# The depthwise convolution of the first stage as part of its input projection

## The chip, the core and the metric

The kernel runs on one core of one Trainium2 chip. Its time is the device time of one launch in microseconds (us), the median of three runs. Beside it there is one execution taken by the hardware profiler, from which all rows below are.

## The reference

A small network of two layers works on four sequences of 1024 tokens of width 128. Each of its four parts gets a layer norm of the stream and adds its result to it: a selective state space block, a mixture of 16 experts, causal attention and a mixture of 8 experts. Only the first half of the first part is touched:

```python
h = rmsnorm(layernorm(x)) * norm_w                  # 4096 tokens x 128
xi, z = split(h @ in_proj_w.T)                      # 256 channels each
xi = silu(causal_conv(xi, conv_w, 4 taps) + conv_b) # every channel by itself
dt, B, C = split(xi @ x_proj_w.T)                   # 8, 16 and 16 columns
delta = softplus(dt @ dt_proj_w.T + dt_proj_b)      # 256 channels
# then the scan over time from delta, B, C and xi; its y is multiplied by silu(z)
```

The convolution is over the four tokens t-3 to t of the same sequence, with zeros ahead of the first.

## The kernel before

All activations are held turned: channels on the 128 partitions, tokens along the row. `mamba_prep` (lines 80 to 380) computes everything up to `delta`, `du = delta * u`, the rows of B and C, `u` (the convolved channels after silu) and `zs` (silu of z); `mamba_scan` follows behind a barrier of all engines, and the later parts behind further ones. Nothing outside `mamba_prep` and the host's layout of weights is touched.

`mamba_prep` works in 8 chunks of 512 tokens. It is a pipeline written out by hand: five engines run one program each, every program is a loop over g, and in step g each engine does its work for chunk a = g (mean, variance, norm factors), chunk f = g - 1 (normed tokens, input projection, z), chunk m = g - 2 (convolution, u) and chunk b = g - 3 (projections to B, C and delta). So there are 11 steps. An engine does its instructions strictly in the order of its program, so an instruction that waits holds all behind it.

In a full step the engines do, in this order:

- TensorE: mean of a (L202), the input projection of f, 4 products of 128x128 by 512 (L209), variance of a (L215), projection of u of b, 2 products (L223), projection of dt of b, 2 products (L230). Every float32 product is recorded as two matmuls.
- ScalarE: table load for logarithm and exponential (L239), square of a (L242), copy of the projected xi of f out of PSUM (L248), two logarithms and two exponentials of a (L253 to L260), copies of the dt rows and of the B and C rows of b (L265, L268), absolute value, exponential and logarithm for the softplus of b (L274, L279, L283), table load and silu of z of f (L287), silu of the convolved chunk m (L294).
- VectorE: normed tokens hT of f (L311), centring of a (L316), xn of f (L321), the three tokens carried over from the chunk before (L326, L329), convolution of m, 2 instructions with the last tap and the bias and 6 with the other taps (L337, L342), six instructions that cut the B and C rows of b in bfloat16 parts (L348 to L356), the positive part of the softplus (L362), delta (L366).
- GpSimd: residual of f (L374), du of b (L380).
- SyncE: the loads, then the stores of zs, u and the B and C rows.

PSUM has one buffer each for the mean (shared with the projection of u), the variance, the four blocks of the input projection and the two of the dt projection. The tokens hT are in one buffer.

Of the kernel before, what the change touches and what calls it, by code (L numbers as in the profile page):

```python
# [5 lines left out]
F32 = mybir.dt.float32  # L6
# [73 lines left out]
def mamba_prep(nc, xT, delta, du, bc_split, const, w, scratch):  # L80
# [5 lines left out]

    with Phase(nc, "prep") as ph:
# [5 lines left out]
        conv_w = ph.sb("conv_w", [P, NBLK, TAPS])  # L93
# [12 lines left out]
        xi = ph.sb("xi", [P, 2, NBLK, HALO + CH])  # L106
        cacc = ph.sb("cacc", [P, NBLK, CH])
# [31 lines left out]
        s_in = ph.sem("in_proj_done")  # L139
        s_xi = ph.sem("xi_copied")  # L140
        s_halo = ph.sem("halo_ready")
        s_cstep = ph.sem("conv_step")
# [18 lines left out]
        with ph.block() as block:  # L161

            @block.sync
            def _(sp):
                x_dram = w["x"]
                for dst, src in ((ones, w["ones_over_d"]), (w_in, w["in_proj"]), (norm_w, w["norm_w"]),
                                 (w_x, w["x_proj"]), (w_dt, w["dt_proj"]), (conv_w, w["conv_w"]),
                                 (conv_b, w["conv_b"]), (dt_b, w["dt_b"])):
                    sp.dma_start(dst[:], src).then_inc(s_w, 16)
                for g in range(NCH):  # L170
                    sp.dma_start(xT[:, g * CH:(g + 1) * CH], x_dram[:, g * CH:(g + 1) * CH]).then_inc(s_x[g], 16)
                for name in ("ident",) + SCAN_CONSTANTS:
                    sp.dma_start(const[name][:], w[name]).then_inc(s_const, 16)
                for g in range(NCH + 3):
                    for sem, chunk, stored, name, src in ((s_zs, g - 1, s_stz, "zs", zs), (s_u, g - 2, s_stu, "u", u)):
# [5 lines left out]
                    if g >= 3:  # L181
                        chunk, half = g - 3, (g - 3) % CPB
# [10 lines left out]
            def _(pe):  # L193
                pe.wait_ge(s_w, 16 * 8)
                pe.wait_ge(s_zero, 5)
                for g in range(NCH + 3):
                    a, f, b = g, g - 1, g - 3
                    if a < NCH:
                        pe.wait_ge(s_x[a], 16)
                        if b >= 1:  # L200
                            pe.wait_ge(s_split, 6 * b)
                        pe.matmul(p_mean[:], ones[:], xT[:, a * CH:(a + 1) * CH], start=True, stop=True).then_inc(s_mean, 1)  # L202
                    if 0 <= f < NCH:
                        pe.wait_ge(s_h, f + 1)
                        if f >= 1:
                            pe.wait_ge(s_xi, f)
                            pe.wait_ge(s_zs, f)
                        for n in range(2 * NBLK):
                            mm = pe.matmul(p_in[:, n], w_in[:, n * P:(n + 1) * P], hT[:], start=True, stop=True)  # L209
                        mm.then_inc(s_in, 1)  # L210
                    if a < NCH:
                        pe.wait_ge(s_sq, a + 1)
                        if a >= 1:
                            pe.wait_ge(s_lnv, 2 * a)
                        pe.matmul(p_var[:], ones[:], sq[:], start=True, stop=True).then_inc(s_var, 1)  # L215
                    if b >= 0:
                        pe.wait_ge(s_u, b + 1)
                        if a < NCH:
                            pe.wait_ge(s_xc, a + 1)
                        elif b >= 1:  # L220
                            pe.wait_ge(s_split, 6 * b)
                        for k in range(NBLK):
                            mm = pe.matmul(p_x[:], w_x[:, k], u[:, b % 2, k], start=(k == 0), stop=(k == NBLK - 1))  # L223
                        mm.then_inc(s_xp, 1)
                        pe.wait_ge(s_dtb, b + 1)
                        if b >= 1:
                            pe.wait_ge(s_abs, b)
                            pe.wait_ge(s_maxd, b)
                        for k in range(NBLK):
# [2079 lines left out]
```

## Time and profile before

| | us |
|---|---|
| median of three runs | 1983.33 (1983.24 to 1988.78) |
| profiled execution, its own time | 1981.44 |
| its span, first to last instruction | 1979.6 |
| the touched stage, start of the span to the first instruction of the scan | 173.8 |

The span is what the profile's times are counted from and to; the execution's own time is 1.8 us more. "Busy" is the time in which an engine works on instructions; a wait is shown as idle time with the instruction that ended it.

### The profile page before, as it was taken

To read this page: it belongs to the slowest core of one execution; us is meant where nothing else is said; L and a number is where in the kernel's file an instruction comes from. 1 tells how busy PE (TensorE), PEld (TensorE's weight loads), DVE (VectorE), ACT (ScalarE), POOL (GpSimd) and SP (SyncE) were. 2 spreads that over 40 slices of the span, in tenths; PEclk is the share of its full clock that TensorE was granted. 3 is DMA by queue.
4 is the path that set the end of the run, shared out by engine and by line. 5 is a ranking of instruction groups with operands and counts; after the bars stand their busy time and mean duration, and the time that the engine had idled before them with its cause. 6 is when DMAs were issued, how large, how long until landed. Compare 5 with 4: busy or idle time off the path is not lost. (4 is left out here: it accounts for less than half of the span.)

```text
span 1979.6 us, 26734 instructions
## 1 busy us (share of the span) xinstructions
PE 1586.2 (80%) x9845; PEld 921.8 (47%) x9867; DVE 1378.5 (70%) x1719; ACT 1228.8 (62%) x2290; POOL 536.0 (27%) x368
## 2 busy tenths in 40 slices
PE   5655889898886329799668888888887769999997
PEld 2222444444434214498333333333332348888886
DVE  4885998989864563375588777877772358676765
ACT  5764997989844002254436676776777428788885
POOL 0222887878761007577000000000000000000000
PEclk8886999999996559899869999999999769999999
DMA  3113545465515101253291101111000023111101
GB/s 101 68 68 136 213 170 213 170 213 175 207 62 185 40 20 53 78 170 120 79 288 34 34 18 35 20 33 34 18 19 2 1 98 125 46 54 43 53 12 43
DMA packets 94370, 175.64 MB, mean 89 GB/s; under 512 B 15258, under 2 KB 51354, under 8 KB 92570
## 3 DMA queue, kind: packets, MB, share of 16 engines
q1 hardware_dynamic: 87586, 163.95, 25.8%
q0 software_dynamic: 6656, 10.00, 1.6%
q8 instruction: 78, 1.28, 0.3%
q14 instruction: 50, 0.41, 0.1%
HBM read 130.52 MB, written 42.89 MB: 88 GB/s over the span
## 5 line engine op out<-in xcount | busy, mean ns | idle before, releaser
L1717 ACT ACTIVATE attn_prob<-attn_p_s 128x512 f32<-128x512 f32 (+3 forms) x768 | 334.1, 489 | 174.5 <-PE attn_p_s L1585 102.1
L1781 DVE TENSOR_REDUCE attn_mx<-attn_p_m 128x2 f32<-128x1024 f32 (+2 forms) x320 | 345.3, 1114 | 76.0 <-PE attn_p_m L1613 40.2
L668 POOL TENSOR_TENSOR scan_hc<-scan_h,scan_c_bc 128x1024 f32<-128x1024 f32 x128 | 299.1, 2360 | 89.2 <-DVE scan_h L641 89.1
L641 DVE TENSOR_TENSOR_SCAN scan_h<-scan_decay,scan_p_b 128x1024 f32<-128x1024 f32 x128 | 284.2, 2269 | 2.3 <-POOL scan_hc L668 1.2
L547 PE MATMUL scan_p_y<-scan_hc,main_ident 128*128 128x512 f32 x512 | 251.1, 614 | 40.5 <-POOL scan_hc L668 29.9
L2120 DVE TENSOR_TENSOR experts_gl<-experts_g,experts_gh 128x1024 fp32r<-128x1024 f32 x128 | 156.5, 1223 | 102.7 <-ACT experts_gh L2098 102.7
L587 ACT ACTIVATE scan_dub_t<-scan_du_t,scan_b_t 128x128 f32<-128x128 f32 x640 | 195.2, 388 | 38.6 <-PE scan_p_b L514 38.4
L2094 ACT ACTIVATE experts_g<-experts_p_h,later_b 128x1024 f32<-128x1024 f32 x128 | 143.3, 1120 | 70.6 <-PE experts_p_h L2066 70.6
L1632 PE MATMUL attn_p_s<-attn_qs,attn_ks 51*128 51x512 bf16 (+3 forms) x768 | 130.2, 335 | 62.3 <-ACT attn_prob L1717 60.4
L1806 POOL DMA_DIRECT2D attn_qs<-attn_mt x64 | 35.8, 565 | 531.3 <-DVE attn_mt L1768 531.3
L1649 PE MATMUL attn_p_o<-attn_prob,attn_vp 128*9 128x512 f32 (+3 forms) x1536 | 161.0, 493 | 0.0
L1613 PE MATMUL attn_p_m<-attn_ks,attn_qs 48*128 48x512 bf16 (+3 forms) x768 | 130.6, 344 | 32.9 <-DVE attn_mx L1781 25.9
L547 PEld LDWEIGHTS scan_p_y<-scan_hc,main_ident 128*128 128x128 f32 x512 | 89.5, 192 | 128.2 <-issue 62.5
L576 ACT ACTIVATE scan_decay<-mamba_delta,scan_a_neg 128x1024 f32<-128x1024 f32 x128 | 141.2, 1136 | 0.6 <-DVE scan_h L641 0.5
L2098 ACT ACTIVATE experts_gh<-experts_g 128x1024 fp32r<-128x1024 f32 x128 | 136.0, 1062 | 4.1
L1632 PEld LDWEIGHTS attn_p_s<-attn_qs,attn_ks 51*128 51x128 bf16 x768 | 37.2, 93 | 189.0 <-ACT attn_prob L1717 158.4
L1372 POOL DMA_INDIRECT slots_scratch<-moe_rows,moe_put x64 | 62.1, 970 | 135.1 <-POOLq L55 115.9
L514 PEld LDWEIGHTS scan_p_b<-main_ident,scan_dub_t 128*128 128x128 f32 x640 | 75.4, 142 | 42.0 <-issue 37.0
L630 DVE TENSOR_TENSOR scan_p_b<-mamba_du,scan_p_b 128x1024 f32<-128x1024 f32 x48 | 58.8, 1227 | 43.1 <-PE scan_p_b L506 43.1
L2066 PE MATMUL experts_p_h<-experts_xh,experts_wh 128*128 128x512 f32 x256 | 79.9, 394 | 11.0 <-DVE experts_wl L2106 11.0
L1380 POOL DMA_INDIRECT y_scratch<-experts_yr,experts_xr x80 | 78.0, 975 | 39.2 <-issue 22.9
L514 PE MATMUL scan_p_b<-main_ident,scan_dub_t 128*128 128x128 f32 x640 | 84.0, 275 | 1.1 <-DVE scan_h L641 1.1
(291 smaller groups left out, 2970.7 us busy)
## 6 DMA issues: line engine op xcount, KB each, us to landing
scan_c_bc<-bc_scratch SPq DMA_DIRECT2D x128, 512.0 KB, 4.0
experts_share<-wt_scratch SPq DMA_DIRECT2D x32, 512.0 KB, 3.7
kx_scratch<-attn_parts SPq DMA_DIRECT2D x24, 256.0 KB, 4.9
qx_scratch<-attn_parts SPq DMA_DIRECT2D x24, 256.0 KB, 5.0
attn_ks<-kx_scratch SPq DMA_DIRECT2D x32, 192.0 KB, 4.0
attn_qs<-qx_scratch SPq DMA_DIRECT2D x64, 96.0 KB, 4.1
slots_scratch<-router_fill SPq DMA_DIRECT2D x4, 1320.0 KB, 9.0
experts_xr<-slots_scratch SPq DMA_DIRECT2D x16, 330.0 KB, 3.1
```

The lines of the kernel that those rows point to most:

```text
L514: mm = pe.transpose(p_b[:, slot, q * P:(q + 1) * P], dub_t[:, z % 2, q], ident[:])
L547: mm = pe.matmul(p_y[:, c * CH:(c + 1) * CH], ident[:], hc[:, n % SLOTS, c * CH:(c + 1) * CH], start=(s == 0), stop=(s == STATE - 1))
L576: act.activation(decay[:, n % DECAYS], delta[:, b, blk], ACT.Exp, scale=a_neg[:, blk, s:s + 1]).then_inc(s_dec, 1)
L587: ins = act.activation(dub_t[:, z % 2, q], du_t[:, b % 2, blk, q], ACT.Copy, scale=b_t[:, b, q, s:s + 1])
L641: dve.tensor_tensor_scan(h[:, n % SLOTS], decay[:, n % DECAYS], p_b[:, slot], 0.0, ALU.mult, ALU.add).then_inc(s_scan, 1)
L668: pool.tensor_tensor(hc[:, n % SLOTS], h[:, n % SLOTS], c_bc[:, n % CRING], ALU.mult).then_inc(s_hc, 1)
L1632: mm = pe.matmul(p_s[:, (e + g) % 3, 0:CH - q0], ks[s][rows, hp, kt * P:(kt + 1) * P], qs[s][rows, half, hp, q0:CH], start=True, stop=not ...
L1649: mm = pe.matmul(p_o[32 * h:32 * h + VW, q0:CH], vp[:, b, kt, n * GH + h], prob[:, (u * NST + t) % RING, h, 0:CH - q0], start=t in half_st ...
L1717: act.activation(prob[:, n % RING, h, 0:CH - q0], p_s[:, e % 3, 0:CH - q0], ACT.Exp, scale=SCALE).then_inc(s_exp, 1)
L1781: dve.tensor_reduce(mx[:, c, :, pairs[0]:pairs[0] + n, qt:qt + 1], p_m[:, x, :, 0:n * wd].rearrange("p g (h w) -> p g h w", h=n), AX.X, AL ...
L2094: act.activation(g[:, t % 2], p_h[:, t % 2], ACT.Gelu_apprx_tanh, bias=b1[:, n % EXP1, m:m + 1]).then_inc(s_g, 1)
L2120: dve.tensor_tensor(gl[:, t % RING], g[:, t % 2], gh[:, t % RING].bitcast(F32), ALU.subtract).then_inc(s_lo, 1)
```

## The change

The convolution has no instructions of its own any more. For each of the four taps j the 256 rows of the projection that give xi are multiplied by the channel's tap j (on GpSimd, once, ahead of the loop), and xi after the convolution is the sum over j of these weights times the tokens shifted by j - 3. The shift is an offset in the row of tokens, which keeps the last three tokens of the chunk before ahead of its own. Weights and tokens are cut in a high and a low part of type float32r, and each product is done as three: high by high, low by high, high by low. The sum is kept in PSUM. So xi of a chunk takes 2 blocks x 4 taps x 3 = 24 products and z takes 2 x 3 = 6, where the two took 4 float32 products. The silu reads PSUM and adds the bias, one instruction for each block. The stage m is dropped: u of chunk f is made in the step of its projection, b is g - 2, and there are 10 steps. In VectorE's program the centring of a is ahead of hT of f; behind hT there are three more instructions, the high part, the carried tokens and the low part. In TensorE's program the order is mean, z, variance, first block of xi, projection of u, second block of xi, projection of dt. The taps come as a broadcast of one row of 4 KB to all partitions, the last of the 8 loads on which every engine waits, ahead of the loads of x. Functions `mean` and `variance`, not shown, hold the products that stood in the loop.

```diff
@@ -84,13 +84,15 @@
 
 
 
+    F32R = mybir.dt.float32r
     with Phase(nc, "prep") as ph:
         ones = const["ones_over_d"]
         w_in = ph.sb("w_in", [P, 2 * INNER])
         w_x = ph.sb("w_x", [P, NBLK, P])
         w_dt = ph.sb("w_dt", [P, NBLK * P])
         norm_w = ph.sb("norm_w", [P, 1])
-        conv_w = ph.sb("conv_w", [P, NBLK, TAPS])
+        taps = ph.sb("taps", [P, TAPS, INNER])
+        w_cut = ph.sb("w_cut", [P, 2, TAPS + 1, INNER], F32R)
         conv_b = ph.sb("conv_b", [P, NBLK])
         dt_b = ph.sb("dt_b", [P, NBLK])
         eps = ph.sb("eps", [P, 1])
...
@@ -103,8 +105,7 @@
-        xi = ph.sb("xi", [P, 2, NBLK, HALO + CH])
-        cacc = ph.sb("cacc", [P, NBLK, CH])
+        h_cut = ph.sb("h_cut", [P, 2, 2, HALO + CH], F32R)
...
@@ -164,22 +169,23 @@
             def _(sp):
                 x_dram = w["x"]
                 for dst, src in ((ones, w["ones_over_d"]), (w_in, w["in_proj"]), (norm_w, w["norm_w"]),
-                                 (w_x, w["x_proj"]), (w_dt, w["dt_proj"]), (conv_w, w["conv_w"]),
+                                 (w_x, w["x_proj"]), (w_dt, w["dt_proj"]),
                                  (conv_b, w["conv_b"]), (dt_b, w["dt_b"])):
                     sp.dma_start(dst[:], src).then_inc(s_w, 16)
+                sp.dma_start(taps[:].rearrange("p j c -> p (j c)"), w["taps"].to_broadcast([P, TAPS * INNER])).then_inc(s_w, 16)
...
-                for g in range(NCH + 3):
-                    for sem, chunk, stored, name, src in ((s_zs, g - 1, s_stz, "zs", zs), (s_u, g - 2, s_stu, "u", u)):
+                for g in range(NCH + 2):
+                    for sem, chunk, stored, name, src in ((s_zs, g - 1, s_stz, "zs", zs), (s_u, g - 1, s_stu, "u", u)):
                         if 0 <= chunk < NCH:
                             half = chunk % CPB
                             sp.wait_ge(sem, chunk + 1)
                             sp.dma_start(scratch[name][chunk // CPB, :, :, half * CH:(half + 1) * CH],
                                          src[:, chunk % 2]).then_inc(stored[chunk % 2], 16)
-                    if g >= 3:
-                        chunk, half = g - 3, (g - 3) % CPB
+                    if g >= 2:
+                        chunk, half = g - 2, (g - 2) % CPB
                         sp.wait_ge(s_crow, chunk + 1)
                         sp.dma_start(scratch["bc"][chunk // CPB, :, half * CH:(half + 1) * CH],
                                      crow[:, chunk % 2]).then_inc(s_stc[chunk % 2], 16)
...
@@ -191,61 +197,92 @@
             @block.tensor
             def _(pe):
...
+
+                def products(out, pairs):
+                    last = 3 * len(pairs) - 1
+                    for i, (j, n, moving) in enumerate(pairs):
+                        for k, (x, y) in enumerate(((0, 0), (1, 0), (0, 1))):
+                            mm = pe.matmul(out, w_cut[:, x, j, n * P:(n + 1) * P], moving[y], start=(3 * i + k == 0), stop=(3 * i + k == last))
+                    return mm
+
+                def tokens(f, j):
+                    return [h_cut[:, f % 2, x, j:j + CH] for x in range(2)]
+
+                def project_z(f):
+                    if f == 0:
+                        pe.wait_ge(s_wc, 1)
+                    pe.wait_ge(s_hc, f + 1)
+                    if f >= 1:
+                        pe.wait_ge(s_zs, f)
+                    for n in range(NBLK):
+                        mm = products(p_in[:, NBLK + n], [(TAPS, n, tokens(f, HALO))])
+                    mm.then_inc(s_z, 1)
+
+                def convolve(f, n):
+                    pe.wait_ge(s_halo, f + 1)
+                    if f >= 1:
+                        pe.wait_ge(s_u, f)
+                    products(p_in[:, n], [(j, n, tokens(f, j)) for j in range(TAPS)]).then_inc(s_in, 1)
+
+                def project_x(b):
+                    pe.wait_ge(s_u, b + 1)
+                    if b + 2 < NCH:
+                        pe.wait_ge(s_xc, b + 3)
+                    elif b >= 1:
+                        pe.wait_ge(s_split, 6 * b)
+                    for k in range(NBLK):
+                        mm = pe.matmul(p_x[:], w_x[:, k], u[:, b % 2, k], start=(k == 0), stop=(k == NBLK - 1))
+                    mm.then_inc(s_xp, 1)
+
+                def project_dt(b):
+                    pe.wait_ge(s_dtb, b + 1)
+                    if b >= 1:
+                        pe.wait_ge(s_abs, b)
+                        pe.wait_ge(s_maxd, b)
+                    for k in range(NBLK):
+                        mm = pe.matmul(p_dt[:, k], w_dt[:, k * P:(k + 1) * P], dtb[:], start=True, stop=True)
+                    mm.then_inc(s_dt, 1)
+
                 pe.wait_ge(s_w, 16 * 8)
+                pe.wait_ge(s_zero, 4)
+                for g in range(NCH + 2):
+                    a, f, b = g, g - 1, g - 2
                     if a < NCH:
+                        mean(a)
                     if 0 <= f < NCH:
+                        project_z(f)
                     if a < NCH:
+                        variance(a)
+                    if 0 <= f < NCH:
+                        convolve(f, 0)
                     if b >= 0:
+                        project_x(b)
+                    if 0 <= f < NCH:
+                        convolve(f, 1)
+                    if b >= 0:
+                        project_dt(b)
 
             @block.scalar
             def _(act):
                 act.wait_ge(s_w, 16 * 8)
-                act.wait_ge(s_zero, 5)
-                for g in range(NCH + 3):
-                    a, f, m, b = g, g - 1, g - 2, g - 3
+                act.wait_ge(s_zero, 4)
+                for g in range(NCH + 2):
+                    a, f, b = g, g - 1, g - 2
                     act.preload_act_table_set(LN_AND_EXP)
                     if a < NCH:
                         act.wait_ge(s_xc, a + 1)
                         act.activation(sq[:], xc[:, a % 2], ACT.Square).then_inc(s_sq, 1)
-                    if 0 <= f < NCH:
-                        act.wait_ge(s_in, f + 1)
-                        act.wait_ge(s_halo, f + 1)
-                        if f >= 2:
-                            act.wait_ge(s_cstep, 8 * (f - 1))
-                        act.activation(xi[:, f % 2, :, HALO:], p_in[:, 0:NBLK], ACT.Copy).then_inc(s_xi, 1)
...
@@ -282,65 +319,59 @@
                             act.wait_ge(s_delta, b)
                         act.activation(lnd[:], expd[:], ACT.Ln, bias=1.0).then_inc(s_ln, 1)
                     if 0 <= f < NCH:
+                        act.wait_ge(s_z, f + 1)
                         if f >= 2:
                             act.wait_ge(s_stz[f % 2], 16 * (f // 2))
                         act.activation(zs[:, f % 2], p_in[:, NBLK:], ACT.Silu).then_inc(s_zs, 1)
...
+                        if f >= 2:
+                            act.wait_ge(s_stu[f % 2], 16 * (f // 2))
+                            act.wait_ge(s_du, f - 1)
+                            act.wait_ge(s_xp, f - 1)
+                        for n in range(NBLK):
+                            act.wait_ge(s_in, f * NBLK + n + 1)
+                            ins = act.activation(u[:, f % 2, n], p_in[:, n], ACT.Silu, bias=conv_b[:, n:n + 1])
+                        ins.then_inc(s_u, 1)
 
             @block.vector
             def _(dve):
                 dve.memset(dtb[:], 0.0).then_inc(s_zero, 1)
                 dve.memset(bc_split[:].bitcast(mybir.dt.uint32), 0).then_inc(s_zero, 1)
-                dve.memset(xi[:], 0.0).then_inc(s_zero, 1)
                 dve.memset(eps[:], EPS).then_inc(s_zero, 1)
                 dve.memset(eps2[:], EPS * EPS).then_inc(s_zero, 1)
                 dve.wait_ge(s_w, 16 * 8)
-                dve.wait_ge(s_zero, 5)
-                for g in range(NCH + 3):
-                    a, f, m, b = g, g - 1, g - 2, g - 3
-                    if 0 <= f < NCH:
-                        dve.wait_ge(s_rms, f + 1)
-                        if f >= 1:
-                            dve.wait_ge(s_in, f)
-                        dve.scalar_tensor_tensor(hT[:], xc[:, f % 2], norm_w[:], rms[:, f % 2], ALU.mult, ALU.mult).then_inc(s_h, 1)
+                dve.wait_ge(s_zero, 4)
+                for g in range(NCH + 2):
+                    a, f, b = g, g - 1, g - 2
                     if a < NCH:
                         dve.wait_ge(s_mean, a + 1)
                         if a >= 2:
                             dve.wait_ge(s_xn, a - 1)
                         dve.tensor_tensor(xc[:, a % 2], xT[:, a * CH:(a + 1) * CH], p_mean[:], ALU.subtract).then_inc(s_xc, 1)
+                    if g == 0:
+                        dve.wait_ge(s_taps, TAPS)
+                        dve.tensor_copy(w_cut[:, 0, 0:TAPS], taps[:]).then_inc(s_wh, 1)
+                        dve.tensor_copy(w_cut[:, 0, TAPS], w_in[:, INNER:]).then_inc(s_wh, 1)
+                        dve.wait_ge(s_wh, 2)
+                        dve.tensor_tensor(w_cut[:, 1, 0:TAPS], taps[:], w_cut[:, 0, 0:TAPS].bitcast(F32), ALU.subtract)
+                        dve.tensor_tensor(w_cut[:, 1, TAPS], w_in[:, INNER:], w_cut[:, 0, TAPS].bitcast(F32), ALU.subtract).then_inc(s_wc, 1)
                     if 0 <= f < NCH:
+                        dve.wait_ge(s_rms, f + 1)
+                        dve.scalar_tensor_tensor(hT[:], xc[:, f % 2], norm_w[:], rms[:, f % 2], ALU.mult, ALU.mult).then_inc(s_h, 1)
+                        if f >= 2:
+                            dve.wait_ge(s_in, (f - 1) * NBLK)
+                        dve.wait_ge(s_h, f + 1)
+                        dve.tensor_copy(h_cut[:, f % 2, 0, HALO:], hT[:]).then_inc(s_hh, 1)
+                        if f % CPB == 0:
+                            dve.memset(h_cut[:, f % 2, :, 0:HALO].bitcast(F32), 0.0).then_inc(s_halo, 1)
+                        else:
+                            dve.wait_ge(s_hc, f)
+                            dve.tensor_copy(h_cut[:, f % 2, :, 0:HALO], h_cut[:, (f + 1) % 2, :, CH:CH + HALO]).then_inc(s_halo, 1)
+                        dve.wait_ge(s_hh, f + 1)
+                        dve.tensor_tensor(h_cut[:, f % 2, 1, HALO:], hT[:], h_cut[:, f % 2, 0, HALO:].bitcast(F32), ALU.subtract).then_inc(s_hc, 1)
                         dve.wait_ge(s_rstd, f + 1)
                         if f >= 1:
                             dve.wait_ge(s_res, f)
                         dve.tensor_tensor(xn[:], xc[:, f % 2], rstd[:, f % 2], ALU.mult).then_inc(s_xn, 1)
-
...
                     if b >= 0:
 
                         tok = slice(b * CH, (b + 1) * CH)
...
@@ -367,13 +398,16 @@
 
             @block.gpsimd
             def _(pool):
-                for g in range(1, NCH + 3):
+                pool.wait_ge(s_w, 16 * 8)
+                for j in range(TAPS):
+                    pool.tensor_tensor(taps[:, j], taps[:, j], w_in[:, 0:INNER], ALU.mult).then_inc(s_taps, 1)
+                for g in range(1, NCH + 2):
                     if g - 1 < NCH:
                         tok = slice((g - 1) * CH, g * CH)
                         pool.wait_ge(s_xn, g)
                         pool.tensor_tensor(xT[:, tok], xT[:, tok], xn[:], ALU.add).then_inc(s_res, 1)
-                    if g >= 3:
-                        b = g - 3
+                    if g >= 2:
+                        b = g - 2
                         seq, seg = b // CPB, slice(b % CPB * CH, (b % CPB + 1) * CH)
                         pool.wait_ge(s_delta, b + 1)
                         pool.wait_ge(s_u, b + 1)
...
@@ -2196,7 +2230,7 @@
-    out["conv_w"] = blocks(i["L0_attn_conv_w"])
+    out["taps"] = c(i["L0_attn_conv_w"].T.reshape(1, TAPS * INNER))
```

## Rows read from the trace of the kernel before

**Rows 1.** The page: chain that ended last, shares of the span by engine
```profile
PE 17%; DVE 0%; ACT 0%; DMA 0%; issue 0%
```

**Rows 2.** Stretches of the stage: us, busy time of each engine, granted clock, DMA
```profile
56.20:73.50 17.30, 10.93 (x20) 4.20 (x20) 14.78 (x22) 12.98 (x17) 4.37 (x2) 0.90 0.18 65
107.90:126.70 18.80, 11.28 (x18) 4.37 (x18) 14.77 (x23) 13.04 (x17) 4.31 (x2) 0.79 0.16 59
```

**Rows 3.** Order of time, one step: start us, us, instruction, [idle before, releaser]
```profile
57.48 5.28 PE L209 MATMUL prep_p_in<-prep_hT,prep_w_in 128*128 128x512 f32 x8 [3.14 <-ACT prep_zs L287]
62.79 1.02 ACT L248 ACTIVATE prep_xi<-prep_p_in 128x1024 f32<-128x1024 f32 x1 [2.57 <-PE prep_p_in L209]
63.45 1.88 PE L223 MATMUL prep_p_mean<-prep_u,prep_w_x 128*128 128x512 f32 x4
66.90 1.98 PE L230 MATMUL prep_p_dt<-prep_dtb,prep_w_dt 128*128 128x512 f32 x4 [1.57 <-ACT prep_dtb L265]
...
68.92 1.26 ACT L274 ACTIVATE prep_absd<-prep_p_dt,prep_dt_b 128x512 f32<-128x512 f32 x2 [1.46 <-PE prep_p_dt L230]
71.31 1.06 ACT L283 ACTIVATE prep_lnd<-prep_expd 128x1024 f32<-128x1024 f32 x1
72.38 1.28 ACT L287 ACT_TABLE_LOAD   x1
72.39 1.23 DVE L366 TENSOR_TENSOR mamba_delta<-prep_maxd,prep_lnd 128x1024 f32<-128x1024 f32 x1 [0.49 <-ACT prep_lnd L283]
73.53 0.75 DVE L311 SCALAR_TENSOR_TENSOR prep_hT<-prep_xc,prep_norm_w,prep_rms 128x512 f32<-128x512 f32 x1
73.67 1.02 ACT L287 ACTIVATE prep_zs<-prep_p_in 128x1024 f32<-128x1024 f32 x1
73.70 2.80 POOL L380 TENSOR_TENSOR mamba_du<-mamba_delta,prep_u 128x1024 f32<-128x1024 f32 x1 [12.36 <-DVE mamba_delta L366]
74.80 2.25 DVE L321 TENSOR_TENSOR prep_xn<-prep_xc,prep_rstd 128x512 f32<-128x512 f32 x1
```

**Rows 4.** Granted clock around the projection's start, columns as in rows 2
```profile
57.40:60.90 3.50, 3.42 (x5) 1.53 (x6) 3.50 (x5) 2.79 (x3) 2.87 (x2) 0.53 0.67 256
60.90:71.70 10.80, 7.51 (x17) 2.67 (x15) 8.78 (x15) 7.22 (x11) 0.44 (x1) 1.00 0.06 21
109.20:115.40 6.20, 6.20 (x8) 2.59 (x9) 6.20 (x9) 2.71 (x3) 3.16 (x2) 0.51 0.49 180
```

**Rows 5.** Order of time, last experts stage: float32r products (cold, warm), a cast
```profile
1610.74 0.69 DVE L2112 CAST experts_xh<-later_lnT 128x1024 fp32r<-128x1024 f32 x1 [4.60 <-PEq L55]
1617.40 1.05 PE L2066 MATMUL experts_p_h<-experts_xh,experts_wl 128*128 128x512 f32 x2
1618.26 1.06 PE L2066 MATMUL experts_p_h<-experts_xl,experts_wh 128*128 128x512 f32 x2
...
1961.96 0.62 PE L2066 MATMUL experts_p_h<-experts_xh,experts_wh 128*128 128x512 f32 x2
1962.41 0.61 PE L2066 MATMUL experts_p_h<-experts_xh,experts_wl 128*128 128x512 f32 x2
```

**Rows 6.** Order of time, the first steps
```profile
7.55 2.05 PE L202 MATMUL prep_p_mean<-main_xT,main_ones_over_d 128*128 128x512 f32 x2 [7.55 <-DMA main_xT<-x_dram]
15.22 0.75 DVE L311 SCALAR_TENSOR_TENSOR prep_hT<-prep_xc,prep_norm_w,prep_rms 128x512 f32<-128x512 f32 x1 [4.79 <-ACT prep_rms L259]
55.03 1.23 DVE L366 TENSOR_TENSOR mamba_delta<-prep_maxd,prep_lnd 128x1024 f32<-128x1024 f32 x1 [0.49 <-ACT prep_lnd L283]
```

**Rows 7.** DMA issues of the first 20 us: KB each, median us to landing
```profile
mamba_sel<-sel_dram SPq DMA_DIRECT2D x1, 512.0 KB, 5.2
```

**Rows 8.** Order of time, the last two steps
```profile
157.39 3.78 PE L223 MATMUL prep_p_mean<-prep_u,prep_w_x 128*128 128x512 f32 x4 [5.90 <-ACT prep_u L294]
169.14 1.22 DVE L366 TENSOR_TENSOR mamba_delta<-prep_maxd,prep_lnd 128x1024 f32<-128x1024 f32 x1 [0.76 <-ACT prep_lnd L283]
170.44 2.34 POOL L380 TENSOR_TENSOR mamba_du<-mamba_delta,prep_u 128x1024 f32<-128x1024 f32 x1 [11.79 <-DVE mamba_delta L366]
```

More of the change, by code:

```diff
@@ L138, in mamba_prep @@
         s_h = ph.sem("h_ready")
-        s_in = ph.sem("in_proj_done")
-        s_xi = ph.sem("xi_copied")
+        s_in = ph.sem("block_convolved")
+        s_taps = ph.sem("taps_applied")
+        s_wh = ph.sem("weights_high")
+        s_wc = ph.sem("weights_cut")
         s_halo = ph.sem("halo_ready")
-        s_cstep = ph.sem("conv_step")
+        s_hh = ph.sem("tokens_high")
+        s_hc = ph.sem("tokens_cut")
+        s_z = ph.sem("z_projected")
         s_u = ph.sem("u_ready")
@@ L193, in _, with mean, variance @@
             def _(pe):
+                def mean(a):
+                    pe.wait_ge(s_x[a], 16)
+                    if a >= 3:
+                        pe.wait_ge(s_split, 6 * (a - 2))
+                    pe.matmul(p_mean[:], ones[:], xT[:, a * CH:(a + 1) * CH], start=True, stop=True).then_inc(s_mean, 1)
+                def variance(a):
+                    pe.wait_ge(s_sq, a + 1)
+                    if a >= 1:
+                        pe.wait_ge(s_lnv, 2 * a)
+                    pe.matmul(p_var[:], ones[:], sq[:], start=True, stop=True).then_inc(s_var, 1)
@@ L194, in _ @@
                 pe.wait_ge(s_w, 16 * 8)
-                pe.wait_ge(s_zero, 5)
-                for g in range(NCH + 3):
-                    a, f, b = g, g - 1, g - 3
+                pe.wait_ge(s_zero, 4)
+                for g in range(NCH + 2):
+                    a, f, b = g, g - 1, g - 2
                     if a < NCH:
[L199 to L202, printed above, removed]
+                        mean(a)
@@ L203, in _ @@
                     if 0 <= f < NCH:
-                        pe.wait_ge(s_h, f + 1)
-                        if f >= 1:
[L206 to L210, printed above, removed]
+                        project_z(f)
                     if a < NCH:
-                        pe.wait_ge(s_sq, a + 1)
@@ L213, in _ @@
-                        if a >= 1:
-                            pe.wait_ge(s_lnv, 2 * a)
-                        pe.matmul(p_var[:], ones[:], sq[:], start=True, stop=True).then_inc(s_var, 1)
+                        variance(a)
+                    if 0 <= f < NCH:
+                        convolve(f, 0)
                     if b >= 0:
[L217 to L229, printed above, removed]
-                            mm = pe.matmul(p_dt[:, k], w_dt[:, k * P:(k + 1) * P], dtb[:], start=True, stop=True)
```

30 lines of the change are left out of this document (removed).

## The prediction

> **What bounds the kernel now.** I read the page first, then the stage's stretches, then the order of time in it. The chain that ended last is all TensorE of the last experts stage [rows 1] and says nothing of this change; but every stage ends at a barrier, so the touched stage, 173.8 us of the 1979.6, counts in full by its own chain. In the stretches [rows 2] no engine of it is full: in a step of 17.3 us VectorE is busy 14.8, ScalarE 13.0, TensorE 10.9, GpSimd 4.4. A step is bound by a chain through them, and the order of time [rows 3] shows it. TensorE's projection waits 3.14 us for the silu of z (57.48), the copy of xi waits 2.57 for the projection (62.79), the four logarithms and exponentials and the copy of the dt rows follow, the dt projection waits for that copy (66.90), the softplus on ScalarE for the dt projection (68.92) until 72.37, then table load and silu of z, and round again. VectorE's convolution lies beside this chain, in none of its links. The stretches are cut at starts of hT, so their lengths are the step: 17.3 us, and 18.8 for a later one [rows 2].
>
> **What goes.** VectorE loses 8 instructions of 512 elements a chunk, which at hT's 0.75 [rows 3] are at most 6 us of 14.8, beside the chain: worth nothing by themselves. ScalarE's copy of xi, 1.02 us, is on the chain. TensorE's projection by 8 records, 5.28 us, is on it too. One step of the loop goes.
>
> **What comes on TensorE.** A float32r product of 512 columns starts 0.43 us after the last at the low clock (1617.40 to 1618.26 for two) and 0.227 at the high one (1961.96 to 1962.41 for two) [rows 5]; a float32 record takes 0.854 and 0.427 (4 records of 1.88 us with the last one's tail [rows 3], 3.78 at the low clock [rows 8]). So at the high clock the three products in parts, 0.68, cost less than one float32 product, 0.85: z gets 1.36 instead of 1.71. But xi takes 24 products, 5.45 us, instead of 1.71. Its order matters more: z, variance, first block, projection of u, second block, dt projection stand in one queue, and the dt projection, which the softplus waits for, is last. In a full step that is 30 x 0.227 + 10 records x 0.427 = 6.81 + 4.27 = 11.08 us in a row. All the others' waits in it are covered: the norm factors (62.79 to 66.90 less the copy, some 3.2 us [rows 3]) end inside first block and projection of u (2.72 + 1.71), the copy of the dt rows inside the second block (2.72). If that cover were gone, each costs its overhang, under 1 us.
>
 With a tail of 0.17 and 0.04 to ScalarE, TensorE's part is 13.3.
>
> **What comes ahead of it.** z of f waits for the low part of the tokens, and VectorE's program has delta of the chunk before, then centring, hT, high part, carried tokens, low part. From the end of the logarithm: delta until du starts, 72.37 to 73.70, 1.33. Then GpSimd's du, 2.34 alone [rows 8]. hT reads two SBUF tiles as xn does, and xn, issued at 74.80 within a du of 2.80 us, took 2.25 where hT took 0.75, and ended just behind it; du took 2.80 where hT had started 0.17 us ahead of it (73.53, 73.70), 2.34 where none had [rows 3, 8]. In the new order du starts first, as the centring stands between, so I let hT wait for its end: 3.67, then hT 0.75, high part 0.42 (half of 0.69 for 1024 elements [rows 5] and overhead; between 0.35 and 0.69), carried tokens 0.12, low part 0.69 (delta's 1.23 is for 1024 elements): z starts 5.7 us behind the logarithm. The nearest other bound is that hT runs inside du and only the cast waits: 0.7 less.
> The Trainium skill ("SBUF — State Buffer", section "SBUF: two separate sides") says that a VectorE instruction with two SBUF inputs and a GpSimd instruction that reads SBUF take one shared pair of ports, whichever starts first, for its whole length. The trace agrees for xn (2.25 us). By this rule hT waits (the 5.7 us here); without it the step is 0.7 shorter and the stage some 4 us.
>
> **The sum of a step.** 5.7 + 13.3 + softplus 3.45 (68.92 to 72.37) = 22.4 us against 17.3.
>
> **The ends of the stage.** Head: the broadcast of the taps, 512 KB, comes ahead of x; the one such load took 5.2 us to land among others [rows 7], between 0 and 4 us of it show at the first mean; I take 2 (twice the size of a chunk of x). GpSimd's four multiplications of 256 elements are about one du (2.3 to 2.8 us), VectorE's cut of the weights 2.7 (0.69 + 0.3 + 1.23 + 0.4); both lie beside square, variance and norm factors of chunk 0, 7.67 us from mean to hT (7.55 to 15.22 [rows 6]); without that cover they cost up to 2. So hT of chunk 0 is at 17.2, z at 19.1; z, variance and 24 products 7.66 + 2.0 and the mean 1.0 give 29.8; centring to low part 2.7, 32.5; then a full burst 13.3 and softplus 3.45: the first delta starts at 49.3 where it was 55.03 [rows 6]: 5.7 won, as a step is missing. Then five full periods, 5 x 22.4 = 112.0 (deltas 1 to 5), the sixth without a variance, 21.5. Tail: load 1.28, silu of z 0.92, two silus of u 1.2, and from the projection of u to delta as now at the low clock, 157.39 to 169.14 = 11.75 [rows 8], 15.2 in all. The last delta starts at 49.3 + 112.0 + 21.5 + 15.2 = 198.0 instead of 169.14; du and the barrier behind it are as before. That is +29 us. The SyncE stores of u come a step earlier behind those of zs, one queue, 0.5 us each: nothing waits for them. Stages behind the barrier are the same.
> The profiled execution would go from 1981.4 (span 1979.6 and 1.8 around it) to 2010.3; the median shown is 1.9 above it, so I predict 2012 us.
>
> **Own range of this case.** Low stretches of 3.4 us (7 bursts x 0.3), hT inside du (6 x 0.7), a head 2 us better: -8. Low stretches of 6.1 us (7 x 1.05) and 2 us more for the load: +9. So 2004 to 2021.
>
> **Rivals.**
> *The clock stays up.* A burst of 13 us instead of 10.8 in three pieces might keep 2.4 GHz through the gap. A step is then 20.4, the head 4 less: 45.3 + 102 + 19.5 + 15.2 = 182, +13, 1996 us. Against it: a gap of 3.1 us lost the clock already [rows 3, 4], and the new one is longer.
> *Faster: TensorE's added work is hidden.* If z were cut and ready while the softplus runs and the 24 products filled TensorE's idle time, the chain would be ScalarE's: load 1.28, silus 2.1, load 1.28, square 0.6 (half a silu), variance 1.0, norm factors and dt rows 3.2, dt projection 2.0, softplus 3.45 = 15.0. Then 49.3 + 75 + 10.8 + 15.2 = 150.3, -19, 1964 us. For it: TensorE has 6.4 idle us a step [rows 2] and a step goes. Against it: the written order of the queues. It decides from a step of 17.6 us: 49.3 + 5p + (p - 0.85) + 15.2 = 169.1.
> *Dearer products.* No row shows float32r products that read tokens shifted by single elements, or sums of 12 of them. If each took the low clock's 0.43 us, by reading or because the clock stays down, a step is 30 x 0.2 = 6 longer, +40 with the head: 2052 us. Against it: the unshifted ones of rows 5.
> *The change doesn't do what it says* would be VectorE no lighter: its three new instructions, 1.2 us, against the convolution's 8 exclude it.
>
> **How the numbers follow.** Forecast 0.73, clock up 0.09, hidden work 0.10 (of it 0.02 within 0.3%, about what a measurement of this kernel can tell from no change), dearer products 0.08. Slower 0.73 + 0.09 + 0.08 = 0.90, same 0.02, faster 0.08. The range goes from the clock's case, 1996, to somewhat above the forecast's own end, 2024.
>
> **What would show it.** Right: z starts some 5.7 us behind each logarithm, with hT idle or long until du ends; from z to the end of the dt projection 13 us without a gap; softplus waits for the dt projection alone; deltas 22.4 us apart; first delta near 49, last near 198. Wrong: deltas under 18 us apart, or a dt projection that waits for ScalarE; a granted clock of 1.00 at the start of z; products over 0.23 us apart at 1.00; hT that ends inside du.

## The result

The changed kernel takes 2016.19 us (median of 4 runs, 2014.04 to 2018.20) against 1983.28 of the kernel before: the ratio is 1.0162, 95% interval 1.0136 to 1.0188, 33 us slower. The prediction was 2012, with a range of 1996 to 2024.

Its span is 2012.2 us where it was 1979.6. VectorE's first instruction of the scan stage starts at 205.35 instead of 174.87, so 30.5 of the 32.6 us are in the touched stage. The code behind it is the same; the offset is 30.2 us where attention's row maxima begin and 33.3 at the norm behind attention. Runs of one kernel differ by more than those 3 us.

The stretches of the profile after: one step, the start of TensorE's burst, the gap, the start of the next burst (columns as in [rows 2]):

```profile
50.00:72.90 22.90, 14.90 (x42) 9.23 (x42) 10.17 (x16) 12.30 (x17) 3.62 (x2) 0.79 0.13 50
54.30:57.80 3.50, 3.45 (x7) 2.48 (x8) 0.59 (x1) 0.00 (x0) 1.27 (x1) 0.50 0.24 91
69.30:77.20 7.90, 0.00 (x0) 0.00 (x0) 6.72 (x9) 7.76 (x9) 2.34 (x1) 0.74 0.26 99
77.20:81.30 4.10, 4.01 (x9) 2.82 (x9) 0.64 (x2) 0.00 (x0) 1.28 (x1) 0.50 0.22 85
```

A step takes 22.9 us instead of 17.3. VectorE's busy time in it fell from 14.8 to 10.2 and TensorE's rose from 10.9 to 14.9. No engine is full, before as after, so a step is still bound by a chain. The same step in order of time, the answer to [rows 3]:

```profile
48.84 1.23 DVE L397 TENSOR_TENSOR mamba_delta<-prep_maxd,prep_lnd 128x1024 f32<-128x1024 f32 x1 [0.76 <-ACT prep_lnd L320]
50.15 2.34 POOL L414 TENSOR_TENSOR mamba_du<-mamba_delta,prep_u 128x1024 f32<-128x1024 f32 x1 [14.47 <-DVE mamba_delta L397]
50.58 2.46 DVE L359 SCALAR_TENSOR_TENSOR prep_hT<-prep_xc,prep_norm_w,prep_rms 128x512 f32<-128x512 f32 x1
53.14 0.43 DVE L363 CAST prep_h_cut<-prep_hT 128x512 fp32r<-128x512 f32 x1
53.60 0.69 DVE L370 TENSOR_TENSOR prep_h_cut<-prep_hT,prep_h_cut 128x512 fp32r<-128x512 f32 x1
54.35 2.93 PE L216 MATMUL prep_p_in<-prep_h_cut,prep_w_cut 128*128 128x512 f32 x6 [8.05 <-DVE prep_h_cut L370]
57.08 1.91 PE L210 MATMUL prep_p_var<-prep_sq,main_ones_over_d 128*128 128x512 f32 x2
58.00 4.06 PE L216 MATMUL prep_p_in<-prep_h_cut,prep_w_cut 128*128 128x512 f32 x12
61.89 1.88 PE L245 MATMUL prep_p_mean<-prep_u,prep_w_x 128*128 128x512 f32 x4
63.21 3.35 PE L216 MATMUL prep_p_in<-prep_h_cut,prep_w_cut 128*128 128x512 f32 x12
66.40 1.88 PE L254 MATMUL prep_p_dt<-prep_dtb,prep_w_dt 128*128 128x512 f32 x4
68.31 1.26 ACT L311 ACTIVATE prep_absd<-prep_p_dt,prep_dt_b 128x512 f32<-128x512 f32 x2 [3.30 <-PE prep_p_dt L254]
70.69 1.06 ACT L320 ACTIVATE prep_lnd<-prep_expd 128x1024 f32<-128x1024 f32 x1
71.78 1.23 DVE L397 TENSOR_TENSOR mamba_delta<-prep_maxd,prep_lnd 128x1024 f32<-128x1024 f32 x1 [0.76 <-ACT prep_lnd L320]
```

The idle times in brackets say what bounds it: the burst waits 8.05 us for the cut tokens, the burst itself has no wait in it, and the softplus waits 3.30 us for the dt projection at its end. hT, 0.75 us of work, lasts 2.46 here: it starts 0.4 us into du and ends 0.5 us behind it (53.04 against 52.49). The eight deltas start at 48.84, 71.78, 95.14, 117.11, 140.02, 163.40, 184.33 and 199.59.

The head, the answer to [rows 6], and the tail, to [rows 8]:

```profile
10.48 2.05 PE L204 MATMUL prep_p_mean<-main_xT,main_ones_over_d 128*128 128x512 f32 x2 [10.48 <-DMA main_xT<-x_dram]
20.58 1.85 PE L216 MATMUL prep_p_in<-prep_h_cut,prep_w_cut 128*128 128x512 f32 x6 [2.73 <-DVE prep_h_cut L370]
33.77 1.68 PE L216 MATMUL prep_p_in<-prep_h_cut,prep_w_cut 128*128 128x512 f32 x6 [2.63 <-DVE prep_h_cut L370]
43.45 1.88 PE L254 MATMUL prep_p_dt<-prep_dtb,prep_w_dt 128*128 128x512 f32 x4
...
187.84 3.78 PE L245 MATMUL prep_p_mean<-prep_u,prep_w_x 128*128 128x512 f32 x4 [7.02 <-ACT prep_u L332]
199.59 1.23 DVE L397 TENSOR_TENSOR mamba_delta<-prep_maxd,prep_lnd 128x1024 f32<-128x1024 f32 x1 [0.76 <-ACT prep_lnd L320]
```

The first mean is 2.9 us later, for the taps' load; the bursts of the first two steps start at the high clock or near it (six products in 1.85 and 1.68 us, where the step above has 2.93).

### The profile page after: what moved, and what is told of

It is laid out like the page before. It is cut to its first block and busy times, and to the rows that moved or that the text cites. A ratio compares the mean times of both kernels' runs of the same rounds, so it can differ in the third digit from the quotient of the medians.

```text
span 2012.2 us, 27067 instructions
## 1 busy us (share of the span) xinstructions
PE 1613.9 (80%) x10043; PEld 959.5 (48%) x10043; DVE 1347.3 (67%) x1674; ACT 1220.5 (61%) x2288; POOL 534.8 (27%) x372
## 5 line engine op out<-in xcount | busy, mean ns | idle before, releaser
L216 PE MATMUL prep_p_in<-prep_h_cut,prep_w_cut 128*128 128x512 f32 x240 | 78.6, 482 | 54.2 <-DVE prep_h_cut L370 54.2
L216 PEld LDWEIGHTS prep_p_in<-prep_h_cut,prep_w_cut 128*128 128x128 f32 x240 | 52.6, 223 | 81.8 <-DVE prep_h_cut L370 57.3
```

## The experiments

The theory: a step is the sum of three pieces in a row. They are the 5.5 us from the logarithm to z, TensorE's whole queue from z to the dt projection (the burst), and the softplus. The rivals: the added products cost wherever they stand; or they lie beside waits that set the step. "Deltas" are the starts of VectorE's delta instruction, one for each chunk, and a step is the time from one to the next. Each run was timed beside the kernel before (1983.4 to 1984.6 us in the three groups). All but two are edits of the changed kernel; those two, of the kernel before, say so.

**The changed kernel again.**

> The changed kernel again, as the mark for the runs beside it: 2016 us, deltas 22.9 us apart, the first at 48.8 and the last at 199.6 in the profile.

2018.99 us (ratio 1.0175, 1.0143 to 1.0207); deltas from 50.26 to 201.09, 22.9 apart. So the slowdown repeats, with 3 us between two sets of runs.

**du behind the cut.**

```diff
                         pool.wait_ge(s_delta, b + 1)
+                        if g < NCH:
+                            pool.wait_ge(s_hc, g + 1)
                         pool.wait_ge(s_u, b + 1)
```

> GpSimd's du of a chunk waits until VectorE has cut the next chunk's tokens, nothing else changes. If du's hold on the shared side of SBUF is what stretches hT from 0.75 to 2.46 us, and z's start is on the chain of each full step, then hT takes 0.75 again, z starts 3.9 us behind the logarithm instead of 5.6, and six steps are 1.7 us shorter: 10 us less than the changed kernel, 2006. Rival: hT is long for another reason, or z's start isn't what the step waits for: within 2 us of the changed kernel.

2001.66 us (1.0090, 1.0056 to 1.0124), 15 to 17 less than the changed kernel, where 10 was expected. From its order of time:

```profile
69.99 1.23 DVE L397 TENSOR_TENSOR mamba_delta<-prep_maxd,prep_lnd 128x1024 f32<-128x1024 f32 x1 [0.76 <-ACT prep_lnd L320]
71.73 0.75 DVE L359 SCALAR_TENSOR_TENSOR prep_hT<-prep_xc,prep_norm_w,prep_rms 128x512 f32<-128x512 f32 x1
73.79 2.50 PE L216 MATMUL prep_p_in<-prep_h_cut,prep_w_cut 128*128 128x512 f32 x5 [6.33 <-DVE prep_h_cut L370]
73.87 2.71 POOL L416 TENSOR_TENSOR mamba_du<-mamba_delta,prep_u 128x1024 f32<-128x1024 f32 x1 [16.48 <-issue]
```

hT is 0.75 again and z starts 3.8 us behind the logarithm, as expected: one added wait on GpSimd makes VectorE faster, and nothing else was changed, so du is what stretched hT. The steps are 20.4 us, 2.4 shorter and not 1.7: the burst takes 20.4 - 3.8 - 3.5 = 13.1 us instead of 13.9 on average, as its stretch at the low clock is shorter too.

**The dt projection first.**

```diff
                         variance(a)
+                    if b >= 0:
+                        project_x(b)
+                        project_dt(b)
                     if 0 <= f < NCH:
                         convolve(f, 0)
-                    if b >= 0:
-                        project_x(b)
-                    if 0 <= f < NCH:
                         convolve(f, 1)
-                    if b >= 0:
-                        project_dt(b)
```

> TensorE does both projections of chunk b ahead of the 24 products of chunk f instead of between and behind them; the same work. Theory (the order of TensorE's queue is the loss, since the softplus waits for the dt projection at its end): 5.6 to z, then z 1.36, variance 0.85, projection of u 1.71, wait for the dt rows 0.65, dt 1.71, low clock 2.0, softplus 3.5 = 17.5 us a step instead of 22.9; six steps, 32 us less than the changed kernel, 1984, about the kernel before. Rival (TensorE's added work costs as such, wherever it stands): 2016, deltas still 22.9 apart.

1978.31 us (0.9969, 0.9953 to 0.9984): 38 to 41 us less than the changed kernel by order alone, and 6 under the kernel before. The start of z in an early step, then a late step:

```profile
69.78 2.93 PE L216 MATMUL prep_p_in<-prep_h_cut,prep_w_cut 128*128 128x512 f32 x6 [2.70 <-DVE prep_h_cut L368]
...
104.85 1.66 PE L216 MATMUL prep_p_in<-prep_h_cut,prep_w_cut 128*128 128x512 f32 x6 [2.70 <-DVE prep_h_cut L368]
107.20 1.88 PE L245 MATMUL prep_p_mean<-prep_u,prep_w_x 128*128 128x512 f32 x4
110.60 1.99 PE L254 MATMUL prep_p_dt<-prep_dtb,prep_w_dt 128*128 128x512 f32 x4 [1.52 <-ACT prep_dtb L300]
112.62 1.27 ACT L309 ACTIVATE prep_absd<-prep_p_dt,prep_dt_b 128x512 f32<-128x512 f32 x2 [1.46 <-PE prep_p_dt L254]
```

The same products run, beside the softplus, and fill the gap ahead of z: TensorE waits 2.70 us there, not 8.05. The first two full steps take 18.4 and 18.2 us; z is slow in them (2.28 and 2.93 us for six products). The next three take 16.9, with z at the high clock (1.64 to 1.66). The wait ahead of z is 2.70 us in all five, so its length alone does not say at which clock z starts. The expected 17.5, with the low clock in every step, lies between. The rival that the products cost as such, wherever they stand, is out.

**Without the low parts** of the convolution, 8 products a chunk for 24.

```diff
-                products(p_in[:, n], [(j, n, tokens(f, j)) for j in range(TAPS)]).then_inc(s_in, 1)
+                products(p_in[:, n], [(j, n, tokens(f, j)) for j in range(TAPS)], ((0, 0),)).then_inc(s_in, 1)
```

> The convolution's products of low parts are left out (8 products a chunk instead of 24), so xi is less exact; z keeps its three. Theory: 16 products of 0.227 us a chunk are on the chain in every step, 3.6 us, 8 chunks, 29 us less than the changed kernel, 1987; a little more where some ran at the low clock. Rival (the step is set by waits and latencies, the products lie beside them): within 5 us of the changed kernel.

1984.92 us (1.0010, 0.9990 to 1.0029), 31 to 34 less where 29 was expected; steps of 18.2 and 19.3 us in turn, 4.1 less on average. 16 products at the high clock are 3.7. So in the written order the products are paid in full: the rival of waits that hide them is out.

**Tokens a step early.** VectorE's lines from hT to the low part move behind the split of B and C and work on chunk a.

```diff
+                    if a < NCH:
+                        cut_tokens(a)
+                    if b >= 0:
                         seq, half = b // CPB, b % CPB
                         dve.wait_ge(s_abs, b + 1)
```

> VectorE makes and cuts the tokens of chunk a in step a, ahead of the positive part of the softplus, so that they are there when the next step begins; TensorE's order is the changed one. Theory: z no longer waits for delta, du and hT. It starts when the silu of z has read PSUM, 2.3 us behind the logarithm, and the variance when the square is there, 5.3 us; then 24 products 5.45, projections 3.4, variance 0.85, softplus 3.5 and up to 2 of low clock: 19 to 20.5 us a step instead of 22.9, six steps, 15 to 23 less than the changed kernel, 1993 to 2001. Rival (the queue's order alone counts, the start of z is covered by other waits): 2016.

1994.93 us (1.0060, 1.0040 to 1.0080), inside the expected 1993 to 2001; steps of 20.4.

```profile
68.23 2.90 PE L216 MATMUL prep_p_in<-prep_h_cut,prep_w_cut 128*128 128x512 f32 x6 [4.98 <-ACT prep_zs L325]
71.23 2.08 PE L210 MATMUL prep_p_var<-prep_sq,main_ones_over_d 128*128 128x512 f32 x2
```

z now waits 4.98 us, for the silu that reads its PSUM, and still starts at the low clock (2.90 us).

**Both edits.** The dt projection first and the tokens a step early.

> Tokens cut a step early and both projections ahead of the 24 products. Theory: ScalarE's list becomes the chain: load 1.28, silus 2.1, load 1.28, square 0.6, variance 1.0, norm factors 2.5, dt rows 0.6, dt projection 2.0, softplus 3.5 = 15 us a step. Stage some 150 us instead of 204: 1965. It is the faster case of the prediction's rivals, now with an order that allows it. Rival (TensorE's work as such holds the step): TensorE has 11.1 us of work at the high clock and 22 at the low one, so 15 would not be reached if the clock stays low: 1990 or more.

1959.78 us (0.9872, 0.9841 to 0.9902), steps of 15.3 us at a granted clock of 1.00. The two edits gave 38 to 41 and 21 to 24 us alone and 56 to 59 together, close to their sum: they shorten different pieces.

**The best order** of those tried. Besides, ScalarE copies the dt rows and the B and C rows right behind the square, and TensorE does the projection of u ahead of the variance. TensorE's part, against the run with both edits:

```diff
                         project_z(f)
+                    if b >= 0:
+                        project_x(b)
                     if a < NCH:
                         variance(a)
                     if b >= 0:
-                        project_x(b)
                         project_dt(b)
```

> As the run before, and the dt rows and the B and C rows are copied by ScalarE ahead of the norm factors, the projection of u is ahead of the variance on TensorE: the dt projection lies beside the norm factors. Theory: 12.6 to 13.5 us a step, with 11.1 us of TensorE's work in it, so that its clock stays high; stage 135 to 140 us, 1950 to 1955. Rival: the step stays at 15 because VectorE's cuts (split of B and C, then tokens, then positive part) are in the way of delta: 1965.

1944.37 us (0.9798, 0.9765 to 0.9830), 2% faster than the kernel before, with steps of 12.8 us. The time is below the expected 1950 to 1955. Its order of time, and the stretch of one step:

```profile
68.37 1.67 PE L216 MATMUL prep_p_in<-prep_h_cut,prep_w_cut 128*128 128x512 f32 x6 [0.36 <-ACT prep_zs L324]
71.80 0.59 ACT L289 ACTIVATE prep_dtb<-prep_p_mean 8x512 f32<-8x512 f32 x1 [0.47 <-PE prep_p_mean L245]
72.45 1.97 PE L254 MATMUL prep_p_dt<-prep_dtb,prep_w_dt 128*128 128x512 f32 x4
73.86 6.13 PE L216 MATMUL prep_p_in<-prep_h_cut,prep_w_cut 128*128 128x512 f32 x24
```

```profile
66.60:79.50 12.90, 12.54 (x44) 7.85 (x43) 10.16 (x16) 12.17 (x17) 3.67 (x2) 1.00 0.22 86
```

TensorE and ScalarE wait less than half a microsecond at a time, each for the other, and both are near full, 12.5 and 12.2 of 12.9 us. Such a step is bound by what these two engines have to do, no longer by waits.

**TensorE kept busy.** 30 products into the variance's PSUM, overwritten afterwards, ahead of each z.

```diff
+                def keep_busy(f):
+                    pe.wait_ge(s_lnv, 2 * f + 2)
+                    for i in range(FILL_N):
+                        pe.matmul(p_var[:], w_cut[:, 0, 0, 0:P], w_cut[:, 0, i % 2:i % 2 + 2].rearrange("p j c -> p (j c)"), start=True, stop=True)
...
+                    if 2 <= f < NCH:
+                        keep_busy(f)
```

> The changed kernel with 30 float32r products of 512 columns ahead of each z from chunk 2 on, into the variance's PSUM, where they are overwritten; they fill the 8 us in which TensorE waits (6.8 us at the high clock). Theory: the granted clock is high at the start of z, each burst is 1.7 to 3 us shorter, six bursts, 10 to 18 us less than the changed kernel, 1998 to 2006. Rival (the low clock is not a matter of the gap ahead of z, or the products delay z): 2016 or more.

2002.19 us (1.0089, 1.0058 to 1.0120), steps of 20.6 instead of 22.9.

```profile
65.79 7.38 PE L226 MATMUL prep_p_var<-prep_w_cut 128*128 128x512 f32 x30
74.46 1.67 PE L217 MATMUL prep_p_in<-prep_h_cut,prep_w_cut 128*128 128x512 f32 x6 [1.30 <-DVE prep_h_cut L378]
```

```profile
68.90:89.50 20.60, 19.30 (x73) 13.38 (x72) 10.28 (x15) 12.34 (x16) 3.69 (x2) 1.00 0.15 56
```

More work on TensorE, 14 to 17 us less time. z starts as late behind the logarithm as in the changed kernel (5.6 us), and the granted clock is 1.00 throughout the step, so the 2.3 us a step are the price of the low clock. The Trainium skill ("TensorE: Matmul & The Clock Gate", section "What's actually happening") says that the low level is the default and that activity releases it; the trace agrees, 0.79 in the changed kernel's step and 1.00 here.

**The kernel before with one tap.** The six instructions at L342 are left out, so the result is not that of the network; only the time counts.

```diff
-                        for j in range(HALO):
-                            for k in range(NBLK):
-                                dve.wait_ge(s_cstep, 8 * m + 2 * j + k + 1)
-                                dve.scalar_tensor_tensor(cacc[:, k], xi[:, m % 2, k, j:j + CH], conv_w[:, k, j:j + 1],
-                                                         cacc[:, k], ALU.mult, ALU.add).then_inc(s_cstep, 1)
```

> The kernel before without the six VectorE instructions of a chunk for the other three taps (they are left out; the tap with the bias stays). Theory: VectorE's convolution lies beside the chain, so taking 4 of its 5 us a chunk off it gives nothing in a full step; within 3 us of the kernel before. Rival (part of the convolution is on the chain): up to 8 x 4 = 32 us less.

1984.03 us, ratio 1.0000 (0.9981 to 1.0019). Six of the eight instructions that the change takes off VectorE are worth nothing in the order of before.

**The kernel before in a better order.** Tokens of a in step a; TensorE: mean, u, variance, dt, input projection; xi copied next to the silus; dt rows ahead of the norm factors.

```diff
                             mm = pe.matmul(p_dt[:, k], w_dt[:, k * P:(k + 1) * P], dtb[:], start=True, stop=True)
                         mm.then_inc(s_dt, 1)
+                    if 0 <= f < NCH:
+                        pe.wait_ge(s_h, f + 1)
...
+                            mm = pe.matmul(p_in[:, n], w_in[:, n * P:(n + 1) * P], hT[:], start=True, stop=True)
```

> The kernel before, all its work and its 11 steps kept, in the order that helped the changed one: tokens hT of chunk a in step a, both projections of b and the variance ahead of the input projection of f, its copy out of PSUM next to the silus, dt rows copied ahead of the norm factors. Theory: ScalarE's list is the chain as in the best run, plus the copy of xi, 1.0 us: 13.8 us a step, and VectorE with 12.4 us of work beside it; 14 x 5 + 12 + 9 + 12 and a head of 48: 151 to 158 us for the stage instead of 173.8, 1961 to 1968 us. That would put the fold itself at some 20 us of gain once the order is right. Rival (VectorE, with its convolution, bounds the step in this order): 16 us a step, 1975.

1973.43 us (0.9950, 0.9934 to 0.9966), with full steps of 15.2 to 15.4 us. The theory's 13.8 us a step was wrong; the rival's 16 and 1975 are near. One step, the stretch of it and VectorE and GpSimd in order of time:

```profile
83.77:98.98 15.21, 10.87 (x20) 4.14 (x20) 14.97 (x21) 13.12 (x17) 3.93 (x2) 0.89 0.21 74
```

```profile
83.77 1.23 DVE L367 TENSOR_TENSOR mamba_delta<-prep_maxd,prep_lnd 128x1024 f32<-128x1024 f32 x1
85.51 2.47 DVE L316 TENSOR_TENSOR prep_xn<-prep_xc,prep_rstd 128x512 f32<-128x512 f32 x1
87.97 1.94 DVE L332 TENSOR_SCALAR prep_cacc<-prep_xi,prep_conv_w,prep_conv_b 128x512 f32<-128x512 f32 x2
88.06 1.57 POOL L375 TENSOR_TENSOR main_xT<-main_xT,prep_xn 128x512 f32<-128x512 f32 x1 [0.63 <-DVE prep_xn L316]
89.84 4.05 DVE L337 SCALAR_TENSOR_TENSOR prep_cacc<-prep_xi,prep_conv_w,prep_cacc 128x512 f32<-128x512 f32 x6
93.81 0.68 DVE L343 CAST prep_hi<-prep_p_mean 96x512 bf16<-96x512 f32 x1
...
98.98 1.23 DVE L367 TENSOR_TENSOR mamba_delta<-prep_maxd,prep_lnd 128x1024 f32<-128x1024 f32 x1
```

VectorE is busy 14.97 of the 15.21 us and waits for no other engine: once the chain is short, VectorE with its convolution is the bound. My sum for it, 12.4 us, was 2.8 short. xn, 0.69 us of work, stands 2.47 in du. And the second of the two instructions of the last tap starts inside GpSimd's residual (88.06 to 89.63) and takes 1.48 us, where the first takes 0.53, as both do at 41.40, with GpSimd idle. The changed kernel in its best order takes 1944.0 us in the same set of runs, 29 less. This is the worth of the whole change once both are reordered; the next run parts it. It holds for these two orders only: the kernel before might gain more if GpSimd's work were moved out of VectorE's way, some 11 us by an estimate (15.2 to the theory's 13.8 us in 8 chunks), and no run tried that.

**The best order in float32.** 8 + 2 products a chunk, nothing cut.

```diff
-                            mm = pe.matmul(out, w_cut[:, x, j, n * P:(n + 1) * P], moving[y], start=(3 * i + k == 0), stop=(3 * i + k == last))
+                        mm = pe.matmul(out, stationary, moving, start=(i == 0), stop=(i == len(pairs) - 1))
```

> The best order with the fold in plain float32: 8 products of xi and 2 of z a chunk, nothing cut in parts. Theory: TensorE then has 8.5 + 0.85 + 0.85 + 3.4 = 13.7 us of work a step against the 12.85 us that the step takes with 30 float32r products (6.8), so it becomes the bound: 14 us a step, 5 to 10 us slower than the best run, 1950 to 1955. Rival (ScalarE's list stays the bound, and VectorE's 1.2 us less and the lighter head show): 1940 to 1945.

> The best version again, as the mark for the run before: 1944 us.

1950.85 us (0.9837, 0.9814 to 0.9860) and, for the mark, 1943.97 (0.9796, 0.9768 to 0.9825).

```profile
65.43 7.03 PE L215 MATMUL prep_p_in<-prep_h_cut,prep_taps 128*128 128x512 f32 x16
76.79 0.59 ACT L288 ACTIVATE prep_dtb<-prep_p_mean 8x512 f32<-8x512 f32 x1 [1.45 <-PE prep_p_mean L244]
```

TensorE is the bound, 13.8 us a step against 12.85; ScalarE waits 1.45 us for it where it waited 0.47. So the three products in parts are worth 7 of the 29 us, and the fold in plain float32 the rest (1973.4 to 1950.9).

## Why the prediction was right, and where it was off

- *VectorE's convolution is beside the chain*: right in that order; without three of its taps the ratio is 1.0000.
- *5.7 us to z, with hT waiting for du*: measured 5.5, hT 2.46. The case chosen, hT outside du, was the right bound, and the run with du behind the cut shows the cause. The Trainium skill ("SBUF — State Buffer", section "SBUF: two separate sides") says of such a pair that whichever starts first holds the shared ports for its whole length. The trace agrees: hT took 2.46 us behind a du that had started first, and 0.75 ahead of it.
- *13.3 us for TensorE*: the order of the queue, with no wait in it, was right; the 2.0 us charged for the low clock was too little. This is the term of the sum that was mis-sized. The second burst, at the high clock, takes 11.6 us (33.77 to 45.33), 0.3 more than the 11.08 and the tail of 0.2: products start 0.232 us apart, not 0.227, and the rest is at the changes between kinds of product. The five bursts of the full steps take 13.9, 14.3, 13.0, 13.9 and 14.4 us (the first is 54.35 to 68.28), so the low clock costs 1.4 to 2.8 us and 2.3 on average, the same 2.3 as in the run that keeps TensorE busy. Five steps took 114.6 us (48.84 to 163.40), not 112.0.
- *Softplus 3.45*: 3.5.
- *The head*: 48.84 against 49.3, but by luck, with errors that cancel. The load showed 2.9 us instead of 2 and z of chunk 0 started at 20.6 instead of 19.1; the first burst took the 9.7 us charged (20.58 to 30.3), but the second ran at the high clock, 11.6 us (33.77 to 45.3) where I had charged 13.3.
- *Sixth step and tail*: 20.9 and 15.3 us against 21.5 and 15.2. The last delta starts at 199.6 against 198.0.
- *+29 us*: the stage gave 30.5, the span 32.6; the rest lies in stages whose code is the same, and no run settles it.
- The rival of hidden work did not come about in the written order. It named the condition, another order of the queues, and put such a step at 15.0 us; both edits gave 15.3, and the best order 12.8, below it. The clock's rival was wrong as a forecast, and right in size: 20.4 us a step predicted with a high clock, 20.6 measured where it was forced. Its counter-argument, that the gap ahead of z is longer than 3.1 us, named the right outcome, but a wait of 2.70 us was followed by either clock in one and the same run.

## What to carry to other kernels

Work moved to another engine is judged by the queue it enters: ask which instruction stands behind it, and who waits for that one. Here the kernel with 24 products ahead of and between two short projections was 33 us slower than before, and with the same products behind them 6 us faster. Shorten the chain first: only then does relief of an engine show. Six VectorE instructions a chunk less gave nothing in the old order; with both kernels reordered, the folded one is 29 us ahead. When you judge a change, give the kernel without it the better order too, or the order's gain is booked to the change.

## What the runs showed of the hardware

- float32r products that read tokens shifted by one to three elements, with twelve in one sum, start 0.23 us apart at the high clock (from the second to the last of 24 in the best order, 74.49 to 79.59 us), as the unshifted ones of [rows 5].
- A VectorE instruction that reads two SBUF tiles and starts during a GpSimd multiplication of SBUF tiles ends only behind it: 2.46 us for 0.75, ending 0.5 us after du. A `tensor_scalar` of 128x512 that starts inside GpSimd's residual took 1.48 us for 0.53.
- TensorE's burst started at the low clock after each wait of some 8 us that followed a mean. After waits of 2.70 us following 24 products and a mean it started below the high clock in two steps and at it in the next three. 7.4 us of products whose results are thrown away, put in the long wait, gave 2.3 us a step back.
